# A Mamba scan on one core: two of the eight time blocks of the scan input scaled and transposed by TensorE with a diagonal of B

## What was changed

PE makes blocks 6 and 7 of every tile as a float32 matmul of the unscaled `duT` block with a 128 x 128 matrix that has B[t, n] on its diagonal, which scales and transposes in one. ACT scales six blocks, DVE none. The diagonals come from a DRAM table with a row of 64 x 2 matrices for each batch: two DMAs on ACT's queue clear both batches' tables (8.4 MB each, from an SBUF row of zeros inside `duT`), then 32 DMAs on SyncE's queue write the diagonals of batch 0 element by element (64 x 2 x 128 elements of 4 bytes), between the stores of the gates and the stores of C. Those of batch 1 are written in the first quarter of the scan, one DMA of 256 elements per state. In the scan each state's pair of matrices (128 KB) is loaded to one of four SBUF tiles ahead of its C row.

```diff
+DIAG = 2
+DIAG_ROW = P * (DIAG * P + 1)
+DIAG_STATES = (4, 1)
+DIAG_DMAS = (NS // DIAG_STATES[0] * DIAG, NS)
...
+def diagonal(states):
+
+    at = states.rearrange("n (p x) -> p n x", x=DIAG * P + 1)[:, :, 0:DIAG * P]
+    return at.rearrange("p n (c t) -> p c n t", t=P)[:, :, :, 0]
...
                 if b == 0:
+                    emptied(sp, ("B", 0, 0))
+                    sp.wait_ge(mem["diag_cleared"], 16 * NB)
+                    for n in range(0, NS, DIAG_STATES[0]):
+                        states = slice(n, n + DIAG_STATES[0])
+                        for c in range(DIAG):
+                            sp.dma_start(diagonal(mem["diag_dram"][0][states, :])[:, c, :], mem["B"][:, BB - DIAG + c, states],
+                                         allow_slow_non_contiguous=True).then_inc(mem["diag_out"], 16)
                     for c in range(NB):
                         emptied(sp, ("C", c, 0))
                         sp.dma_start(mem["C_dram"][c], C_sb[:]).then_inc(C_out, 16)
...
+            def clear(b):
+
+                rows = mem["diag_dram"][b][:, 0:P * DIAG * P].rearrange("n (p x) -> p n x", p=P)
+                nc.scalar.dma_start(rows, zeros.unsqueeze(1).broadcast_to([P, NS, DIAG * P])).then_inc(mem["diag_cleared"], 16)
...
+            clear(0)
             act.wait_ge(zeroed, 1)
             copy_xi(0)
             gates(0)
             copy_x(1)
+            clear(1)
             convolved(0)
...
                 b, m = BLOCKS[i]
+                if b == 1 and m == 0:
+                    dve.wait_ge(mem["diag_cleared"], 16 * NB)
                 for half in range(2):
...
-    STEP_AHEAD = 2
-    ACT_CH = BB - 1
+    ACT_CH = BB - DIAG
...
+                if half == 0:
+                    sp.wait_ge(mem["diag_out"], 16 * sum(DIAG_DMAS[:b + 1]))
                 with nc.sync.Fori(0, TURNS) as turn:
                     at = Turn(quarter, turn)
                     for n in range(BODY):
 
+                        sp.wait_ge(in_full, at.tiles + QM * (n - N_C) + QM + IN_FREE)
+                        state_n = bass.ds(turn * BODY + n, 1)
+                        block_rows = mem["diag_dram"][b][state_n, 0:P * DIAG * P].rearrange("a (p c t) -> p (a c) t", p=P, c=DIAG)
+                        sp.dma_start(B_diag[n % N_C][:], block_rows).then_inc(row_in[n % N_C], 16)
+                        if quarter == 0:
+
+                            sp.dma_start(diagonal(mem["diag_dram"][1][state_n, :]), mem["B"][:, BB - DIAG:BB, bass.ds(QD * NS + turn * BODY + n, 1)],
+                                         allow_slow_non_contiguous=True).then_inc(mem["diag_out"], 16)
                         sp.wait_ge(prod_done, at.tiles + QM * (n - N_C) + QM + PROD_FREE)
                         row = mem["C_dram"][b, bass.ds(turn * BODY + n, 1), :]
-                        sp.dma_start(C_all[n % N_C][:], row.broadcast_to([P, L])).then_inc(C_in[n % N_C], 16)
+                        sp.dma_start(C_all[n % N_C][:], row.broadcast_to([P, L])).then_inc(row_in[n % N_C], 16)
...
-                for c in range(BB):
-                    last = nc.tensor.transpose(inp[i % N_IN][:, c * P:(c + 1) * P], inT[n % N_T][:, c, k * P:(k + 1) * P], mem["ident"][:])
+                for c in range(ACT_CH):
+                    nc.tensor.transpose(inp[i % N_IN][:, c * P:(c + 1) * P], inT[n % N_T][:, c, k * P:(k + 1) * P], mem["ident"][:])
+                if k == 0:
+                    pe.wait_ge(row_in[n % N_C], at.row_loads + (n // N_C + 1) * ROW_LOADS)
+                quarter = at.quarter + 1 if n >= BODY and at.ends else at.quarter
+                for c in range(ACT_CH, BB):
+                    last = nc.tensor.matmul(inp[i % N_IN][:, c * P:(c + 1) * P], chunks(quarter)[:, c, k * P:(k + 1) * P], B_diag[n % N_C][:, c - ACT_CH, :],
+                                            start=True, stop=True)
                 last.then_inc(in_full, 1)
...
-            def form(at, n):
-
-                s, col = divmod(n, SUB)
-                if col == 0:
-                    dve.wait_ge(cols_done, at.subs + s + 1)
-                quarter = at.quarter + 1 if n >= BODY and at.ends else at.quarter
-                for c in range(ACT_CH, BB):
-                    last = nc.vector.tensor_scalar(inT[n % N_T][:, c, :], chunks(quarter)[:, c, :], B_now[s % 2][:, c, col:col + 1], None, ALU.mult)
-                last.then_inc(inT_dve, 1)
-
...
-                        dve.wait_ge(in_full, at.tiles + QM * n + QM + IN_FREE)
-                        form(at, n + STEP_AHEAD)
```

More of the change, by code:

```diff
@@ L309, in stage_mixer_in @@
         log_step, delta_done, du_done = sem("log_step"), sem("delta_done"), sem("du_done")
+        zeros = duT[:, 1, 0, 0:DIAG * P]
         N_W2 = 3
@@ L499, in _ @@
                 last = nc.vector.memset(quad_bias[:, k:k + 1], -LOG1P_SCALE * centre)
+            last = nc.vector.memset(zeros, 0.0)
             last.then_inc(set_done, 1)
@@ L590, in stage_scan @@
     Y_HALVES = 2
-    IN_FREE, SCAN_FREE, PROD_FREE, SUM_FREE = 3, 4, 8, N_PROD
+    ROW_LOADS = 2 * 16
+    IN_FREE, SCAN_FREE, PROD_FREE, SUM_FREE = QM * N_C, 4, 8, N_PROD
     with ExitStack() as ctx:
@@ L607, in stage_scan @@
         sz = sb("sz_q", [P, QM, L])
+        B_diag = [sb(f"B_diag{i}", [P, DIAG, P]) for i in range(N_C)]
         inp = [ctx.enter_context(nc.psum_tensor(f"inp{i}", [P, L], F32)) for i in range(N_IN)]
@@ L614, in stage_scan @@
         x_again = [decay[i][:].rearrange("p (n d) -> p n d", d=D) for i in range(N_DECAY)]
-        ld_skip, sz_in, ld_w, ld_x = sem("ld_skip"), sem("sz_in"), sem("ld_wout"), sem("ld_x_again")
-        ld_cx = sem("ld_cx")
-        C_in = [sem(f"C_in{i}") for i in range(N_C)]
+        ld_start, sz_in, ld_w, ld_x = sem("ld_start"), sem("sz_in"), sem("ld_wout"), sem("ld_x_again")
+        row_in = [sem(f"row_in{i}") for i in range(N_C)]
         zeros_set, warmed = sem("zeros_set"), sem("warmed_exp")
         cols_done = sem("cols_done")
-        inT_act, inT_dve = sem("inT_act"), sem("inT_dve")
+        inT_act = sem("inT_act")
         in_full = sem("in_full")
@@ L639, in __init__ @@
                 self.subs = quarter * (NS // SUB) + turn * (BODY // SUB)
-                self.C_loads = quarter * (NS // N_C * 16) + turn * (BODY // N_C * 16)
+                self.row_loads = quarter * (NS // N_C * ROW_LOADS) + turn * (BODY // N_C * ROW_LOADS)
         def chunks(quarter):
@@ L650, in _ @@
         def _(sp):
-            sp.dma_start(skip[:], io["skip"]).then_inc(ld_skip, 16)
-            sp.dma_start(mem["cx"][:], io["ctx_1024"].rearrange("b j d -> j b d")).then_inc(ld_cx, 16)
+            sp.dma_start(skip[:], io["skip"]).then_inc(ld_start, 16)
+            sp.dma_start(mem["cx"][:], io["ctx_1024"].rearrange("b j d -> j b d")).then_inc(ld_start, 16)
             sp.dma_start(w_out[:], io["L0_attn_W_out"].rearrange("(m p) n -> p m n", p=P)).then_inc(ld_w, 16)
@@ L671, in _ @@
                 sp.dma_start(x_again[i], x_blocks[:, i * L // D:(i + 1) * L // D, :]).then_inc(ld_x, 16)
-            sp.wait_ge(ld_cx, 16)
         @block.scalar
@@ L705, in transposes @@
                     pe.wait_ge(inT_act, at.steps + n + 1)
-                    pe.wait_ge(inT_dve, at.steps + n + 1)
                 pe.wait_ge(scan_done, at.tiles + i - N_IN + 1 + SCAN_FREE)
-                for c in range(BB):
-                    last = nc.tensor.transpose(inp[i % N_IN][:, c * P:(c + 1) * P], inT[n % N_T][:, c, k * P:(k + 1) * P], mem["ident"][:])
+                for c in range(ACT_CH):
[6 more added lines that the diff above has]
+                                            start=True, stop=True)
                 last.then_inc(in_full, 1)
@@ L839, in steps @@
                     scan(at, i)
-                    if k == 0 and (not end or n + STEP_AHEAD < BODY):
-                        dve.wait_ge(in_full, at.tiles + QM * n + QM + IN_FREE)
-                        form(at, n + STEP_AHEAD)
                     if first and at.quarter and i == 1:
@@ L849, in _ @@
             columns(Turn(0, 0), 0)
-            for n in range(STEP_AHEAD):
-                form(Turn(0, 0), n)
-            dve.wait_ge(ld_skip, 16)
+            dve.wait_ge(ld_start, 16 * 2)
             for quarter in range(QUARTERS):
@@ L885, in _ @@
                         if k == 0:
-                            pool.wait_ge(C_in[n % N_C], at.C_loads + n // N_C * 16 + 16)
+                            pool.wait_ge(row_in[n % N_C], at.row_loads + (n // N_C + 1) * ROW_LOADS)
                         pool.wait_ge(scan_done, at.tiles + i + 1 + SCAN_FREE)
@@ L1632, in build @@
             mem[name] = nc.dram_tensor(name, shape, F32, kind="Internal").ap()
+        mem["diag_dram"] = [nc.dram_tensor(f"diag_dram{b}", [NS, DIAG_ROW], F32, kind="Internal").ap() for b in range(NB)]
         mem["cx"] = sb("cx", [S2, NB, D])
@@ L1639, in build @@
             mem["duT"] = sb("duT", [P, NB, BB, DI])
+            mem["diag_out"] = mixer.enter_context(nc.semaphore("diag_out"))
```

(1 more changed line is left out.)

## The computation

```python
def step(h, inputs):
    d_t, B_t, C_t, u_t = inputs
    dA = jnp.exp(d_t[:, :, None] * A)
    h = h * dA + (d_t * u_t)[:, :, None] * B_t[:, None, :]
    y_t = jnp.einsum('bdn,bn->bd', h, C_t)
    return (h, y_t)
```

## The kernel as it stood

| | before |
|---|---|
| median of three runs | 1902.89 us |
| the profiled execution's own time | 1896.02 us |
| its span | 1894.2 us |
| first and last start of a POOL product (L889) | 182.6 us and 1456.8 us |
| POOL idle ahead of a product until the scan (L804) was done | 54.8 us in 16 pieces, the first of 14.86 us |
| ACT: one pass of 7 scaled blocks and 2 exponentials, start to start, at 703 to 713 us | 4.88 us |
| DVE: mean of the one scaled block (L797, x256) | 457 ns |
| PE, 1000 to 1300 us: busy | 240.70 us |
| granted TensorE clock, 250 to 1300 us | 0.98 to 0.99 |
| DMA in the mixer's second and third slice of 47 us | 9 and 6 GB/s |
| ACT has done its first and its second batch of copies `copy_x` | at 14.8 and 48.5 us |

### Profiler output for the unedited kernel

One profiled execution on the slowest core, in us unless ns is written; L12 is line 12 of the kernel. 1 busy time (PEld: TensorE's weight loads), 2 busy tenths in 40 slices (PEclk: granted clock), 3 DMA queues, 4 the chain that ended last, 5 costly groups with the idle time before them and its releaser, 6 DMA issues. The chain is left out here.

```text
span 1894.2 us, 31499 instructions
## 1 busy us (share of the span) xinstructions
PE 1546.6 (82%) x10500; PEld 1284.1 (68%) x10500; DVE 1585.4 (84%) x1544; ACT 1455.4 (77%) x2642; POOL 1363.4 (72%) x618
## 2 busy tenths in 40 slices
PE   7977777777778888777888877888887899998897
PEld 3434777777677777766777776777776776777584
DVE  6676999999999999989999999999998425553357
ACT  3657999999999999989999998999996023332242
POOL 0044999999899999979999997999998002220633
PEclk9977999999999999989999998999999979997999
DMA  3003333333323333323333342332333236000464
GB/s 119 9 6 108 109 111 111 106 105 112 122 91 112 108 106 109 134 78 106 108 111 111 111 134 79 110 107 107 111 112 122 90 109 212 0 0 1 149 196 134
DMA packets 84818, 192.88 MB, mean 102 GB/s; under 512 B 9091, under 2 KB 46175, under 8 KB 84719
## 3 DMA queue, kind: packets, MB, share of 16 engines
q1 hardware_dynamic: 81647, 183.13, 28.7%
q0 software_dynamic: 3072, 8.39, 1.5%
HBM read 165.90 MB, written 25.59 MB: 101 GB/s over the span
## 5 line engine op out<-in xcount | busy, mean ns | idle before, releaser
L889 POOL TENSOR_TENSOR prod<-x,C_all 128x1024 f32<-128x1024 f32 x512 | 1219.7, 2398 | 71.7 <-DVE x L804 54.8
L804 DVE TENSOR_TENSOR_SCAN x<-decay,inp 128x1024 f32<-128x1024 f32 x512 | 1149.3, 2270 | 15.0 <-ACT decay L692 5.3
L709 PE MATMUL inp<-ident,inT 128*128 128x128 f32 x4096 | 558.8, 280 | 259.6 <-DVE x L804 133.9
L686 ACT ACTIVATE inT<-duT,B_now 128x256 f32<-128x256 f32 x1792 | 741.5, 500 | 16.4 <-PE inp L709 16.4
L709 PEld LDWEIGHTS inp<-ident,inT 128*128 128x128 f32 x4096 | 451.4, 143 | 353.4 <-ACT inT L686 154.5
L692 ACT ACTIVATE decay<-delta,rates_now 128x1024 f32<-128x1024 f32 x512 | 559.5, 1143 | 11.0 <-DVE x L804 11.0
L717 PE MATMUL yT<-ident,prod 128*128 128x128 f32 x4096 | 538.4, 275 | 2.5 <-POOL prod L889 2.5
L717 PEld LDWEIGHTS yT<-ident,prod 128*128 128x128 f32 x4096 | 470.6, 143 | 5.7 <-POOL prod L889 3.4
L1061 POOL TENSOR_TENSOR p<-p,den 128x1232 f32<-128x1232 f32 x16 | 36.0, 2249 | 119.4 <-DVE den L1025 119.4
L797 DVE TENSOR_SCALAR inT<-duT,B_now 128x256 f32<-128x256 f32 x256 | 116.8, 457 | 0.2 <-PE inp L709 0.2
L489 POOL TENSOR_TENSOR delta<-pos,delta 128x1024 f32<-128x1024 f32 x8 | 18.8, 2354 | 126.4 <-DVE delta L557 126.4
(11 more groups left out here) (182 smaller groups left out, 1174.4 us busy)
## 6 DMA issues: line engine op xcount, KB each, us to landing
C_all<-C_dram SPq DMA_DIRECT2D x256, 512.0 KB, 3.7
xs_dram<-zero SPq DMA_DIRECT2D x2, 2944.0 KB, 17.7
eo_dram<-eo SPq DMA_DIRECT2D x46, 128.0 KB, 2.7
xs<-xs_dram SPq DMA_DIRECT2D x22, 256.0 KB, 3.0
sz_dram<-sz SPq DMA_DIRECT2D x8, 512.0 KB, 2.6
sz_q<-sz_dram SPq DMA_DIRECT2D x4, 1024.0 KB, 6.3
vo_dram<-vo SPq DMA_DIRECT2D x2, 1232.0 KB
vo_in<-vo_dram SPq DMA_DIRECT2D x2, 1152.0 KB
```

Of the source, the lines that this page charges most:

```text
L686: last = nc.scalar.activation(inT[n % N_T][:, c, :], chunks(quarter)[:, c, :], ACT.Identity, scale=B_now[s][:, c, col:col + 1])
L709: last = nc.tensor.transpose(inp[i % N_IN][:, c * P:(c + 1) * P], inT[n % N_T][:, c, k * P:(k + 1) * P], mem["ident"][:])
L804: nc.vector.tensor_tensor_scan(state[i % N_STATE][:], decay[i % N_DECAY][:], inp[i % N_IN][:], 0.0, ALU.mult, ALU.add).then_inc(scan_done, 1)
L889: nc.gpsimd.tensor_tensor(prod[i % N_PROD][:], state[i % N_STATE][:], C_all[n % N_C][:], ALU.mult).then_inc(prod_done, 1)
```

## Measured

Slower: a run takes 2.2% more time than it did.

The changed kernel takes 1941.07 us, the median of four runs (1931.08 to 1951.28), against 1900.55 us for the kernel before in the same comparison: a ratio of 1.022, with a 95% interval of 1.017 to 1.027. It is slower by some 40 us. The profiled executions differ by 35.1 us (spans of 1929.3 and 1894.2 us), and this splits at the scan: its first product starts at 185.0 us instead of 182.6 (+2.4), from there to the end of the last product it takes 1325.7 us instead of 1276.6 (+49), and what follows takes 418.6 us instead of 435.0 (-16).

What follows compares the result with a forecast made beforehand. The prediction took POOL to pace the scan at 2.40 us per tile. From 1903 us it took 18 for the scan and added 20 for the later start: 1905 us, range 1872 to 1948.

Steps and rivals of the forecast that it cites:

- 18 us won in the scan: Scan: with DVE and ACT at about 4.5 us per state, it takes some 1259 us, a gain of 18.
- a way to 1945 us: Diagonal writes ahead of the scan: each 4-byte packet costs the whole 0.107 us, writes take 110 us, total about 1945 us.
- POOL keeps 2.38 to 2.40 us per tile, so it sets the pace: Scan: DVE and ACT fall to about 4.5 us per state, POOL stays and paces: 512 x 2.40 = 1229 us.
- this possibility: Scan: POOL's products might also shorten without DVE's scaling, giving less than 1882 us; no size given.
- The loss is ahead of the scan: Before the scan: clears and 4-byte writes end at 140 to 170 us, delaying its start about 20 us (0 to 60).
- faster way: Ahead of the scan: clears and diagonal writes end by 133 us, giving 1882 us in all.
- its gaps hold it: PE in the scan: four more matmul instructions per state add about 0.45 us, which fits in PE's idle gaps.

## Review

### Why the prediction was right and wrong

The measured 1941 us lies inside the forecast of 1872 to 1948 us, but at its upper end, and not for the reason given there. The forecast was 1905 us: 18 us won in the scan, 20 us lost ahead of it. Neither term held. The forecast also named a way to 1945 us, packets of 4 bytes that cost 0.107 us each; the time came within 4 us of that, but the packets cost at most 0.015 us. That the number fell into the range is luck.

**Main cause: DVE's small copies wait behind POOL.** The change freed DVE and ACT, so that scanned tiles queued up for POOL, and every eight states DVE's two small copies of the columns of B and the rates (float32 `tensor_scalar`, SBUF to SBUF) were held until POOL had run out of states: 4.38 us for a pair instead of 0.32, 136 us in 31 pairs instead of 10. DVE itself then set the pace: in 16 tiles it needs 16 x 2.19 us of scans, 4.38 us of copies and 1.7 us of waiting for PE, 41.1 us, and 32 times that is 1316 us, close to the 1326 us of the scan. The proof is a kernel in which only the kind of these two instructions is different: with a reduction over an axis of one element in place of the multiplication by 1.0, on the same engine at the same place, they took 0.19 and 0.16 us, and the whole kernel 1841.1 us, 100 us less than the changed one and 0.971 of the kernel before. With the copies on ACT it was 1841.8 us.

The Trainium skill's page "SBUF — State Buffer", section "Who interferes with whom", says that DVE and GpSimd share one pair of SBUF ports, that `tensor_scalar` can enter a mode that takes it, that whichever engine issued first keeps the pair for its whole instruction while the other is blocked fully, and that `tensor_reduce` never contends on trn2. By that rule a copy waits for the end of a product; the traces agree on which instruction is held (4.42 us) and which is not (0.19 us). Here the wait was longer than one product: 4.42 us across a boundary between two of 2.36 us.

**The step that failed first: "POOL keeps 2.38 to 2.40 us per tile, so it sets the pace".** It had two errors. POOL did not set the pace, since the forecast took DVE's remaining instructions at their durations of before; these held only as long as DVE was the late engine and POOL had nothing queued. In the kernel before, all 31 pairs began when the next product was not ready, and took 0.32 us. With the two blocks turned by plain transposes and no table, where the stalls stay, one pair came at the same point of a product (2.31 us into it) with the next ones ready, and took 2.43 and 2.38 us. This is read from the traces; no run changes the queue alone. And 2.40 us was not POOL's own pitch but that of DVE, which gave it a new tile 0.08 us before most of its products; with tiles waiting POOL needs 2.33 us. The forecast named this possibility and gave it no term. So the change held a gain of some 55 us (0.971 of 1896 us), three times the 18 of the forecast. The trace of before had a hint of both: the scaled block on DVE, the same kind of instruction, took 457 ns on average (minimum 319, median 499, maximum 2437 ns in the tile view), so part of its time was a wait.

**The step "The loss is ahead of the scan", 20 us: it measured 2.4 us.** The order of events was told rightly (clears, then diagonals, then C's store), but both sizes were wrong. A clear of 8.4 MB landed in 26.3 us, where 35 to 50 had been taken for one. A 4-byte packet took at most 15 ns of an engine and not half of 107 ns: a mean over packets of 2.2 KB says little about one of 4 bytes. The writes were done by 102 us, 31 us before DVE's second copy of C. The forecast's faster way, with the writes done by 133 us, is what happened ahead of the scan; its 1882 us should read 1903 - 18 = 1885.

**The step "its gaps hold it", for PE: right where the scan is paced by POOL.** The step: the four more instructions per state, 0.11 us each, fit into the idle time of PE. Their size was right (0.11 us from one to the next). Without stalls the diagonal with all its DMA traffic costs 7 to 11 us, about 4 of them before the first product. Beside the stalls it costs 17 to 23 us (1941 us against 1918.5 us with plain transposes and no table), and DVE's wait for PE is 54.0 us there against 20.6 us. Behind a stall, in which PE has nothing to do for 3.6 us, the granted clock is 0.50 for some 5 us.

**Not explained:** what follows the scan is 16 us shorter in the profiled execution of the changed kernel, at a granted TensorE clock of 0.90 in its first 100 us, where that of the kernel before shows 0.79. The other kernels tried here have 432 to 434 us there, at 0.79 to 0.80, like the kernel before with 435. That execution is the fastest of its four, so the 49 us that the scan lost may show better what the change costs in the others; no trace shows them.

### What to carry to other kernels

When a change lets tiles queue up for POOL, look at what DVE still does in between, however small: price each float32 `tensor_scalar` from SBUF to SBUF not at its present duration but at what POOL has queued, and give it to ACT or write it as an instruction that is not held. In a profile, compare the minimum with the median of a group: a copy of 64 elements with 0.16 us at least and 4.4 us in the median is a wait that no list of waits shows. And a cost that is taken from a mean over another kind of packet needs a wide range of its own.

### What the runs showed of the hardware

- A DVE `tensor_scalar` of 128 x 64 float32, which took 0.16 us where POOL had nothing queued, took up to 4.46 us in the changed kernel beside back-to-back POOL `tensor_tensor` of 2.36 us each. It was passed over at the end of one product in 19 of 31 cases. A DVE `tensor_reduce` of the same size took 0.18 to 0.20 us beside the same POOL work, and ACT's copy 0.24 us.
- POOL's products of 128 x 1024 float32 followed each other every 2.33 us where tiles were waiting. The 2.40 us of the kernel before was the pace at which DVE delivered them; no trace here shows that a DVE instruction made a product longer.
- In the changed kernel PE had nothing to do for 3.6 us in a stall; the granted TensorE clock was 1.00 before it and 0.50 (1.2 of 2.4 GHz) from 1078 to 1083 us, and six weight loads took 1.14 us instead of 0.69.
- DMA writes of 4 bytes each from SBUF to DRAM took at most 15 ns per packet and engine (0.69 of 16 engines for 22 us, 16384 packets), and a fill of 8.4 MB in packets of 1 KB landed in 26.3 us.
- The instructions of a float32 matmul of 128 x 128 by 128 columns, two to a matmul, follow each other every 0.11 us, as transposes do: four of them are 0.53 us of weight loads, six transposes 0.69 us, at a granted clock of 1.00.
